# Closing three output blocks on ScalarE and GpSimd, two more fp32 expert units, and a new order of units

## The diff under test

Two more second expert units, (1,2) and (2,1), are computed whole in fp32. Blocks 0 to 2 are closed in two steps: ScalarE takes relu of the accumulator into the output tile, GpSimd adds x there. Block 3 is still closed by VectorE. The accumulator is free for the next block once ScalarE has read it. The four lists of units have a new order. The diff, whole:

```diff
@@ -125,7 +125,7 @@
 QP = 2
 NUNIT = 4
 
-WHOLE_W2 = [(3, 1)]
+WHOLE_W2 = [(1, 2), (2, 1), (3, 1)]
 
 
 def split_until(k, j):
@@ -166,26 +166,25 @@
 
 ORDER = {
     "PE":
-        "warm7 t0 gb wc t1 t2 u0 t3 u1 u2 u3 y0 y1 z0 y3 z1 a0 y2 a1 X00 z2 X10 z3 a2 a3 X20 X30 X40 X41 X50 Et0 H41  "
-        "J41 X51 H51 Ex0 J51 Ew00 El0 Ew01 X60 X61 Eo0 Y61 Et1 H61 J61 X62 Y62 Ew02 Ex1 H62 El1 J62 Eq00 Eq01 Eq02  "
-        "Ew03 Eo1 X63 Ew10 Et2 Y64 X64 H64 J64 Ew11 Ew12 Y65 Ex2 X65 H65 J65 El2 Ew13 X66 Eq03 H66 Y66 J66 Ew20 Ew21  "
-        "Eo2 Et3 Eq10 Eq11 Eq12 Eq13 Ex3 Ew22 Ew23 El3 Eq20 Ew30 Ew31 Eo3 Eq21 Eq22 Eq23 Ew32 Ew33 Eq30 Eq31 Eq32  "
+        "warm7 gb t0 wc t1 t2 u0 u1 u2 y0 t3 y1 z0 u3 z1 y2 a0 a1 y3 X00 z2 X10 z3 a2 a3 X20 X30 X40 X41 X50 Et0 H41  "
+        "J41 X51 H51 Ex0 J51 Ew00 Ew01 El0 X60 X61 Eo0 Y61 Et1 H61 J61 Ew02 Y62 X62 Ex1 H62 El1 J62 Ew03 Ew10 Eq00  "
+        "Eq01 Eo1 X63 Eq02 X64 Y64 Et2 H64 J64 Ew11 Ew12 X65 Ex2 H65 Y65 J65 El2 Ew13 Eq03 X66 H66 Y66 J66 Eo2 Ew20  "
+        "Eq10 Ew21 Eq11 Et3 Eq12 Eq13 Ew22 Ex3 Ew23 Ew30 El3 Eq20 Ew31 Ew32 Eo3 Eq21 Eq22 Eq23 Ew33 Eq30 Eq31 Eq32  "
         "Eq33",
     "ACT":
-        "load table t0 gb wc t1 t2 t3 y0 adj y1 lw0 y3 a0 y2 a1 G00 ew0 G10 a2 T00 lw1 a3 T10 G20 G30 T20 T30 G40 F40  "
-        "T40 hb0 hb1 hb2 G50 F50 G41 T50 F41 eb T41 hb3 G51 F51 T51 ew1 ew2 ew3 G60 F60 T60 Eo0 lw2 Em00 G61 F61 T61  "
-        "Ex1 Em01 Em02 G62 F62 T62 Eo1 G63 F63 T63 Em03 Em10 G64 F64 T64 Ex2 Em11 G65 F65 T65 Em12 Em13 G66 F66 T66  "
-        "Eo2 Em20 Em21 Ex3 Em22 Em23 Eo3 Em30 Em31 Em32 Em33",
+        "load table gb t0 wc t1 t2 adj y0 t3 y1 lw0 a0 y2 a1 y3 G00 ew0 G10 a2 lw1 a3 T00 T10 G20 G30 T20 hb0 T30 G40  "
+        "F40 hb1 T40 hb2 hb3 G50 F50 G41 T50 F41 eb T41 G51 F51 T51 ew1 G60 F60 T60 Eo0 lw2 ew2 Em00 G61 F61 T61 ew3  "
+        "Ex1 Em01 Em02 G62 F62 T62 Eo1 G63 F63 T63 Em03 Em10 G64 F64 T64 Em11 Ex2 G65 F65 T65 Ef0 Em12 Em13 G66 F66  "
+        "Eo2 T66 Em20 Ef1 Em21 Ex3 Em22 Em23 Eo3 Em30 Ef2 Em31 Em32 Em33",
     "DVE":
-        "ls0 ls1 u0 ls3 u1 ls2 u3 z0 u2 z1 a0 a1 eb0 eb1 z2 C00 z3 a2 C10 a3 K10 K00 C20 eb2 C30 K20 K30 C40 eb3 eb4  "
+        "ls0 ls1 u0 u1 ls2 ls3 u2 z0 z1 u3 a0 a1 C00 z2 eb0 eb1 eb2 z3 a2 C10 a3 K00 K10 C20 eb3 C30 K20 eb4 K30 C40  "
         "K40 Es0 C50 I41 K50 C41 En0 K41 Ey0 I51 Ex0 C51 L41 K51 L51 Ep0 Eg0 Ec0 Er0 Eh0 C60 K60 Ek00 Ek01 Em00 Es1  "
-        "I61 C61 En1 K61 Ek02 Ex1 Em01 Em02 Ep1 Eg1 I62 Ec1 C62 Er1 Eh1 K62 L62 Ek03 C63 Ek10 K63 Em03 Es2 Em10 I64  "
-        "C64 En2 K64 Ek11 Ek12 Ex2 Em11 I65 C65 Ep2 Eg2 K65 Ec2 Ek13 Ef0 Em12 Em13 Er2 I66 C66 Eh2 K66 L66 Ek20 Es3  "
-        "Ek21 Em20 En3 Em21 Ef1 Ex3 Ek22 Ek23 Ep3 Eg3 Ec3 Er3 Eh3 Em22 Em23 Ek30 Ek31 Em30 Ef2 Ek32 Ek33 Em32 Em33  "
-        "Ef3",
+        "I61 C61 En1 K61 Ek02 Ex1 Em01 Em02 Ep1 I62 Eg1 C62 Ec1 Er1 Eh1 K62 L62 Ek03 C63 Ek10 K63 Em03 Es2 Em10 I64  "
+        "C64 En2 K64 Ek11 Ek12 Ex2 Em11 I65 C65 Ep2 Eg2 K65 Ek13 Ec2 Er2 Eh2 Em13 I66 C66 Ek20 K66 L66 Em20 Es3 Ek21  "
+        "En3 Ek22 Ex3 Ek23 Em22 Ep3 Eg3 Ec3 Er3 Eh3 Em23 Ek30 Ek31 Em30 Ek32 Ek33 Em32 Em33 Ef3",
     "Pool":
-        "const0 lp1 lp0 lp3 gbias lp2 lw0a lw0b ew0a ew0b lw1a e10 e11 e12 e13 e20 hb0 e21 hb1 hb2 lw1b p0 e22 e23  "
-        "const1 hb3 e30 e31 lw2a ew1a ew1b p1 lw2b ew2a ew2b ew3a ew3b e4 p2 p3",
+        "const0 const1 lp0 lp1 lp2 lp3 gbias lw0a lw0b ew0a ew0b lw1a e10 lw1b e11 e12 e20 e13 hb0 e21 e22 hb1 hb2  "
+        "hb3 p0 e23 e30 e31 lw2a ew1a ew1b p1 lw2b ew2a ew2b ew3a ew3b e4 p2 p3 f0 f1 f2",
 }
 
 
@@ -313,7 +312,7 @@
         xn2_ready, xn2T_ready, xn2T_hi_ready, xn2T_lo_ready = (sem(n) for n in ("xn2_ready", "xn2T_ready", "xn2T_hi_ready", "xn2T_lo_ready"))
         logits_ready, pick_step, oh_ready, ohT_ps_ready, ohT_ready = (sem(n) for n in ("logits_ready", "pick_step", "oh_ready", "ohT_ps_ready", "ohT_ready"))
         mid_ready, mid_masked, hm_ready, hm_lo_ready, hm_used = (sem(n) for n in ("mid_ready", "mid_masked", "hm_ready", "hm_lo_ready", "hm_used"))
-        out_ready = sem("out_ready")
+        acc_read, out_ready, last_ready = sem("acc_read"), sem("out_ready"), sem("last_ready")
         stored = sem("stored")
 
         N_CONST = 3
@@ -415,7 +414,7 @@
                     sp.dma_start(ew_raw[r * E + t * P // HE:r * E + (t + 1) * P // HE, W2_AT:W2_AT + E * HE], w2_v[r, t]).then_inc(w2_loaded, 16)
 
             for k in range(NBLOCK):
-                sp.wait_ge(out_ready, k + 1)
+                sp.wait_ge(*((out_ready, k + 1) if k < NBLOCK - 1 else (last_ready, 1)))
                 sp.dma_start(out_d[:, cols(k)], out_sb[:, cols(k)]).then_inc(stored, 16)
             sp.wait_ge(stored, 16 * NBLOCK)
 
@@ -534,6 +533,10 @@
                     x2_final_p2(int(n))
                 elif kind == "e4":
                     x2_final_p3()
+                elif name[0] == "f":
+                    k = int(name[1])
+                    pool.wait_ge(acc_read, k + 1)
+                    nc.gpsimd.tensor_tensor(out_sb[:, cols(k)], out_sb[:, cols(k)], x2T[:, cols(k)], ALU.add).then_inc(out_ready, 1)
                 else:
                     k = int(name[1])
                     power(ve2, ln2_var, rs2, mv2, ln2_moments, k + 1, slice(tiles(k).start, tiles(k).stop), ln2_rstd)
@@ -782,7 +785,7 @@
                     o = acc_ps[:, 0:BLOCK]
                     if j == 0:
                         if k > 0:
-                            pe.wait_ge(out_ready, k)
+                            pe.wait_ge(acc_read, k)
                         pe.wait_ge(eb_cat_made, 3)
                         pe.wait_ge(ohT_ready, k + 1)
                         nc.tensor.matmul(o, eb_cat[:, 0:P], ohT[0:3 * E, cols(k)], start=True, stop=False)
@@ -911,6 +914,10 @@
                 elif kind == "o":
                     act.wait_ge(ohT_ps_ready, k + 1)
                     nc.scalar.copy(ohT[:, cols(k)], misc_ps[:, :].bitcast(BF16)[0:4 * E, 0:BLOCK]).then_inc(ohT_ready, 1)
+                elif kind == "f":
+                    act.wait_ge(hm_used, NUNIT * (k + 1))
+                    act.wait_ge(x2T_ready[k], X2T_PIECES[k])
+                    nc.scalar.activation(out_sb[:, cols(k)], acc_ps[:, 0:BLOCK], ACT.Relu).then_inc(acc_read, 1)
                 else:
 
                     i = k * NUNIT + j
@@ -1130,7 +1137,7 @@
                     dve.wait_ge(hm_used, NUNIT * (k + 1))
                     dve.wait_ge(x2T_ready[k], X2T_PIECES[k])
                     nc.vector.scalar_tensor_tensor(out=out_sb[:, cols(k)], in0=acc_ps[:, 0:BLOCK], scalar=0.0, in1=x2T[:, cols(k)],
-                                                   op0=ALU.max, op1=ALU.add).then_inc(out_ready, 1)
+                                                   op0=ALU.max, op1=ALU.add).then_inc(last_ready, 1)
 
             def unit(name):
                 if name[0] in "uza" and len(name) == 2:
```

## What the kernel has to compute

```python
x = x + gnn_lstm(layernorm(x), adj, ...)   # [32, 256, 128]
x = x + moe_ffn(layernorm(x), ...)
# gnn_lstm
h = relu(adj @ (x @ Wg0 + bg0))            # per batch entry
h = relu(adj @ (h @ Wg1 + bg1))
for p in 1, 2, 3, 4:                       # windows of p tokens
    last = lstm_last(Wih[p-1], Whh[p-1], b[p-1], windows of p tokens of h)
    h[:, p-1::p] = last                    # only whole windows
# moe_ffn, 32 experts with 32 hidden units, each token uses its best one
idx = argmax(x @ router_w.T + router_b)
h = relu(x @ W1[idx] + b1[idx])
out = relu(h @ W2[idx] + b2[idx])
```

## Baseline

| | before |
|---|---|
| median time | 88.9 us |
| profiled execution, own time | 89.32 us |
| its span, slowest core | 87.5 us |
| spans of the 8 cores | 86.0 to 87.5 us |
| granted TensorE clock | 1.00 (0.999 on one core) |
| TensorE matmul busy | 80.8 us (92%) |
| VectorE busy | 66.9 us (76%) |
| ScalarE busy | 52.7 us (60%) |
| GpSimd busy | 29.6 us (34%) |

### Profiler output for the unedited kernel

How to read it: one execution, slowest core, us unless ns; L and a number is a source line. 1 busy time by engine, 2 the same in 40 slices (tenths; PEclk the granted TensorE clock), 3 DMA queues, 4 the chain that set the end, 5 groups by cost and what they waited for, 6 DMA issues and landing times.

```text
span 87.5 us, 1703 instructions; the slowest of 8 cores (86.0 to 87.5 us)
## 1 busy us (share of the span) xinstructions
PE 80.8 (92%) x519; PEld 70.2 (80%) x519; DVE 66.9 (76%) x193; ACT 52.7 (60%) x122; POOL 29.6 (34%) x72
## 2 busy tenths in 40 slices
PE   5979899999999999789999999999999699999970
PEld 1549598998988877668796899899999499989960
DVE  1330973455876789978999997999999899999960
ACT  2435263699988995977839538766748343515410
POOL 6007474028357994405899032120000040000000
PEclk9999999999999999999999999999999999999999
DMA  1689998832110000000000000000001000100101
GB/s 37 111 281 220 250 286 258 304 119 72 48 45 7 4 0 0 0 0 0 0 7 0 0 0 0 0 0 0 7 4 60 0 0 7 60 0 0 60 0 60
DMA packets 4574, 5.05 MB, mean 58 GB/s; under 512 B 885, under 2 KB 3286, under 8 KB 4566
## 3 DMA queue, kind: packets, MB, share of 16 engines
q1 hardware_dynamic: 4564, 4.95, 19.7%
q10 hardware_dynamic: 2, 0.00, 0.0%
HBM read 4.42 MB, written 0.52 MB: 57 GB/s over the span
## 4 chain that ended last, share of the span: by engine, by line
PE 72%; DVE 8%; ACT 6%; DMA 5%; issue 2%; POOL 2%; SPq 0%; DVEq 0%; POOLq 0%
PE bank L708 11%; DMA x_nat<-in_x_nat 5%; PE bank L664 5%; PE bank L548 5%; PE bank L591 4%; ACT gact L899 4%; PE bank L798 4%; PE bank L802 4%; PE bank L550 4%; PE bank L549 4%; PE bank L799 4%; PE bank L601 4%; PE bank L774 3%; PE bank L778 3%; PE bank L775 3%
## 5 line engine op out<-in xcount | busy, mean ns | idle before, releaser
L899 ACT ACTIVATE gact<-bank,gbias 128x256 f32<-128x256 f32 (+1 forms) x52 | 22.4, 493 | 3.0 <-PE bank L708 1.1
L1120 DVE SCALAR_TENSOR_TENSOR bank<-bank,b,ohT 128x256 f32<-128x256 f32 x32 | 13.5, 482 | 0.0
L921 ACT ACTIVATE hm_hi<-bank 128x512 fp32r<-128x512 f32 x15 | 8.7, 596 | 7.8 <-DVE bank L1120 6.0
L708 PE MATMUL bank<-hf,lw_whole 128*128 128x256 f32 (+1 forms) x40 | 11.1, 413 | 0.0
L950 DVE SCALAR_TENSOR_TENSOR hm_lo<-bank,hm_hi 128x512 fp32r<-128x512 f32 x15 | 9.9, 679 | 0.1
L454 POOL TENSOR_TENSOR ve<-mv,eps 128x2 f32<-128x2 f32 x8 | 2.0, 250 | 23.4 <-DVE mv L959 23.4
L905 ACT ACTIVATE tc<-cell 128x256 f32<-128x256 f32 (+1 forms) x15 | 6.4, 438 | 4.5 <-DVE cell L1024 4.0
L774 PE MATMUL bank<-xn2T_hi,ew_hi 128*128 128x256 f32 x32 | 8.9, 301 | 0.2 <-issue 0.2
L474 POOL TENSOR_TENSOR x2T<-h_of_p,xT 128x64 f32<-128x64 f32 (+6 forms) x18 | 6.1, 365 | 8.0 <-DVE h_of_p L1050 8.0
L708 PEld LDWEIGHTS bank<-hf,lw_whole 128*128 128x128 f32 x40 | 7.1, 190 | 1.7 <-issue 0.2
L798 PE MATMUL bank<-hm_hi,ew_hi 128*128 128x256 f32 x30 | 8.4, 301 | 0.0
(11 more groups left out here) (129 smaller groups left out, 204.9 us busy)
## 6 DMA issues: line engine op xcount, KB each, us to landing
lw_whole<-in_lstm_w SPq DMA_DIRECT2D x4, 256.0 KB, 7.4
lw_raw<-in_lstm_w SPq DMA_DIRECT2D x3, 256.0 KB, 7.0
ew_raw<-in_expert_w SPq DMA_DIRECT2D x33, 16.0 KB, 9.0
x_nat<-in_x_nat SPq DMA_DIRECT2D x4, 128.0 KB, 4.2
xT<-in_xT SPq DMA_DIRECT2D x1, 512.0 KB, 7.4
ew_raw<-in_expert_w SPq DMA_DIRECT2D x1, 512.0 KB, 7.9
out_x<-x_nat SPq DMA_DIRECT2D x4, 128.0 KB, 1.9
adj<-in_adjT SPq DMA_DIRECT2D x1, 256.0 KB, 4.3
```

What stands on the lines that cost most here:

```text
L708: nc.tensor.matmul(gate_ps(k, i, q), lw_whole[:, w, q * P:q * P + P], hf[:, u // 2, 0:N], start=False, stop=True).then_inc(gate_ready[k], 1)
L899: nc.scalar.activation(gact[:, BUFFER[k], q, 0:N], gate_ps(k, i, q), ACT.Tanh if q == G_ else ACT.Sigmoid, bias=gbias[:, b:b + 1]).then_in ...
L1120: last = nc.vector.scalar_tensor_tensor(out=o, in0=o, scalar=b1[:, at:at + 1], in1=ohT[:, cols(k)], op0=ALU.add, op1=ALU.mult)
```

## Expected

The prediction took TensorE, busy nearly the whole span, as the bound. It summed 88.9 - 0.7 (head) - 0.7 (block 3's transpose) + 0.28 (fp32 units) = 87.8, less eased waits: 87.6 us, range 86.9 to 88.8.

## Measured

Run time went down by 0.62%.

The changed kernel took 88.49 us, median of 9 runs (88.23 to 88.95); the kernel before, run beside it, 89.32 us (88.84 to 90.19). The ratio is 0.9938, 95% interval 0.991 to 0.9967: faster by 0.3 to 0.9%, about 0.55 us, where 1.3 us was forecast. The two medians lie further apart, 0.83 us, just beyond the 0.80 us at which that interval ends.

What follows compares the result with a forecast made beforehand.

Steps and rivals of the forecast that it cites:

- 0.7 us for the head: Before the first adjacency product: GpSimd serving batch 0 first starts it about 1.0 us earlier, of which 0.7 us is won.
- The wait ahead of block 3's transpose, 0.7 us: TensorE's 0.8 us hole at 69.73, waiting for the last recurrent step: four units placed there win 0.7 us.
- The fp32 units, 0.28 us paid: Second units on TensorE: fp32 takes 0.86 us, split 0.72; two more fp32 units add 0.28 us.
- a wrong remark: VectorE time freed by the fp32 units, and three closings of 0.42 us each moved off it, are not on TensorE's path.
- The small rest: Waits that VectorE eases, at no named place: a little less time, from 87.8 to 87.6 us.

## Afterwards

### Why the prediction had the direction right and the size wrong

The forecast was 87.6 us, 1.3 us less, made of 0.7 won at the head, 0.7 at a wait ahead of block 3's transpose, 0.2 by eased waits, and 0.28 paid for fp32 units. The kernel became faster by 0.6% (ratio 0.9938, interval 0.991 to 0.9967).

**The main cause of what was measured.** TensorE no longer stands 0.79 us ahead of the first transpose of block 3's x, because two second units of block 1 now run there. The slowest core of the kernel before and that of the changed one:

```profile
69.73 0.41 PE L714 MATMUL bank<-ident,x2T 128*128 128x128 f32 x2 [0.79 <-DVE x2T L1057]
...
69.92 0.38 PE L717 MATMUL bank<-ident,x2T 128*128 128x128 f32 x2
```

With these two units put back behind the transpose, in TensorE's list alone, the wait came back with 1.16 us. This order pays only together with the parts that relieve VectorE (the fp32 units and the closings on ScalarE and GpSimd). Measured from TensorE's first product on 340 columns, where the three- and four-step recurrences start, to the start of the last closing, the old order with the new parts takes 48.85 us, the new order with the old parts 49.82, both new 48.11, both old 48.68. Given the new parts, the new order is worth 0.74 us there; it loses 0.13 in the stretch from the first gate product to those 340 columns, and the parts cost 0.17. That leaves 0.44 us, in line with the 0.43 us by which the mean span of the cores fell, and with the ratio (0.29 to 0.80 us of 88.9). The slowest core of a run gained 0.70 us; the 0.27 us above the average core's gain are not traced to a cause.

The 0.74 us can be placed. These are TensorE's steps into four transposes, from the start of the instruction before to the start of the transpose, in us, with the new parts; within 0.02 they are the same on all eight cores:

| step into the transpose of | old order | new order |
|---|---|---|
| block 2's one-hot mask | 0.34 | 0.22 |
| block 3's x | 1.00 | 0.12 |
| block 3's normalized rows | 0.12 | 0.56 |
| block 3's one-hot mask | 0.38 | 0.13 |
| sum | 1.84 | 1.03 |

These four steps give 0.81 us; the rest of the stretch is 0.07 longer.

**The step that failed: 0.7 us for the head.** The forecast had the first adjacency product 1.0 us earlier, since GpSimd would compute batch 0's reciprocal root ahead of batch 1's, and TensorE passing on 0.7 of it. The root did come earlier, but TensorE passed on nothing that the runs can show. With the head's old order put back into the changed kernel the ratio to before was 0.9942 (0.9912 to 0.9972), against 0.9938 (0.991 to 0.9967) with the new one, and the cores' mean span 86.29 us against 86.31. The slowest core took 86.91 us against 86.76, so at most a small part of the 0.7 can be there, and that is not clear of noise. Two things were missed. First, the slowest core, on which the estimate was made (core 3, first adjacency product at 9.33 us), was one of three where batch 1's data landed late: VectorE began on them at 5.63 us there, and at 3.84 to 4.16 on five of the eight cores. The first adjacency product of the eight cores came at 8.11 to 9.33 us. This is core 7 of the kernel before:

```profile
5.04 0.71 POOL L456 TENSOR_TENSOR rs<-ve,half_neg 128x2 f32<-128x2 f32 x1
...
5.99 0.69 POOL L456 TENSOR_TENSOR rs<-ve,half_neg 128x2 f32<-128x2 f32 x1
...
6.94 0.61 DVE L995 SCALAR_TENSOR_TENSOR u_s<-bank,rs,gb 128x128 f32<-128x128 f32 x2 [2.33 <-PE bank L586]
...
8.18 1.89 PE L591 MATMUL bank<-adj,u_s 128*128 128x256 f32 x8
...
14.07 0.47 PE L646 MATMUL bank<-hin_hi,lw_hi 128*128 128x256 f32 x1
```

The scaling waits for TensorE here, with GpSimd done before. So it was on three cores; on the other five GpSimd's root came last, but on two of these adjacency began at 8.11 and 8.29 us all the same. Second, work was moved as well as a wait: batch 3's transposes and projection stood ahead of the first adjacency product and now stand behind it. They are these pieces in the chain of the changed kernel's core 0:

```profile
9.56 0.22 PE bank L582 x2
...
11.09 0.45 PE bank L589 x4
```

So from the first adjacency product to the first gate product the changed kernel takes 6.63 to 6.66 us on every core, the kernel before 5.89 to 5.99 where data were early and 6.25 to 6.26 where they were late. In the medians over the cores adjacency starts 0.44 us earlier (8.10 against 8.54) and this stretch is 0.69 longer (6.63 against 5.94). Core 7 of the changed kernel starts adjacency at 7.38, 0.80 earlier than above, and its first gate product at 14.04, 0.03 earlier:

```profile
7.38 1.13 PE L594 MATMUL bank<-adj,u_s 128*128 128x256 f32 x4 [0.41 <-DMA adj<-in_adjT]
...
14.04 0.47 PE L649 MATMUL bank<-hin_hi,lw_hi 128*128 128x256 f32 x1
```

**The wait ahead of block 3's transpose, 0.7 us: right at its place, though a part of it moved.** It was 0.78 to 0.79 us on every core and is gone; a wait of 0.28 us came 3 us later, for the same block's normalized rows, so the two waits together give 0.51. The table above has the steps in which the order gave the rest of its 0.74 us.

**The fp32 units, 0.28 us paid: roughly right, beside a wrong remark.** Both parts put into the old order cost 0.17 us together. But the prediction called the VectorE time that they and the moved closings free off TensorE's path. In the old order no more than about 0.1 us of it showed (0.17 paid and not 0.28). The remark does not hold for the order that came with it: with the two units split again the changed kernel had a wait of 1.03 us for a remainder and a ratio of 1.0091 (1.0057 to 1.0125), and with the three closings back on VectorE the stretch grew by 0.40 us, about one closing of 0.42. The sum happened not to need this remark; the reading of the change does.

**The small rest.** The 0.2 us for waits that VectorE eases stood on no row. With the old order the relief of VectorE gave about 0.1 us at most; the shorter steps into the two one-hot transposes, 0.37 us, came with the order, against 0.13 us lost in the middle stretch. Which move of the order costs these 0.13 us is open.

### What to carry to other kernels

Before a hole at the start is priced from the slowest core's page, read the same rows on the other cores: a hole that depends on when data land can be smaller or absent there, and what was ahead of the earlier start must still be done after it. Count the engine's work from the new start to the next landmark; when it has grown by what the start has moved, nothing is won. An order of units and what relieves an engine are one change: undone one at a time, each of the two parts looked worth 0.4 to 1.25 us here, while put into the old order both together cost 0.17, so a cost measured by undoing one part holds for that order alone.

### What the runs showed of the hardware

Past the first gate product the cores repeat each other closely: the last stretch of 48 us lay between 48.08 and 48.15 us on the eight cores of the changed kernel, and between 48.61 and 48.73 in the kernel before. Before it, while input data still land, they scatter by over a microsecond: the first gate product came at 14.07 to 15.59 us in the kernel before, at 14.04 to 15.09 in the changed one. Two kernels that differ only ahead of that stretch, the changed one with the new and with the old head, both took 48.11 us in the median. A difference of 0.1 us in this kernel can be read from one trace of such a stretch, while the interval of the times over 9 runs was 0.57% wide, or 0.5 us.

An fp32 unit costs TensorE time partly behind its end. Its four pieces start 0.22 us apart and the next matmul 0.03 us after the fourth, 0.68 us in all, and that fp32r matmul takes 0.31 us to the next start where 0.12 is usual: starts at 82.01 and 82.32 against 82.32 and 82.44 in the changed kernel's timeline. The 0.68 and the 0.19 above the usual step make about the 0.86 us that the chain gives the unit.
